# Position-gated attention: the floors move from VectorE to ScalarE, and ScalarE's order of work is changed

## The chip, the core and the metric

The kernel runs on one core of one Trainium2 chip. The metric is the device time of the whole program in microseconds, the median of the runs. The program is a small decoder of two layers; the change touches only its second stage, the self-attention of layer 1.

## The reference

Layer 1's attention is a softmax attention whose logits get a learnt term that depends on a position. The position of a key is not its index: it is a sum of gates from that key to the end, cut off at 63.

```python
def _cope(q, sim, pos_emb):
    G = jax.nn.sigmoid(sim)
    P = jnp.flip(jnp.cumsum(jnp.flip(G, axis=-1), axis=-1), axis=-1)
    P = jnp.minimum(P, T_MAX - 1)
    P_floor = jnp.floor(P)
    P_ceil_i = jnp.ceil(P).astype(jnp.int32)
    P_floor_i = P_floor.astype(jnp.int32)
    E = jnp.einsum('bnc,ct->bnt', q, pos_emb)
    E_ceil = jnp.take_along_axis(E, P_ceil_i, axis=-1)
    E_floor = jnp.take_along_axis(E, P_floor_i, axis=-1)
    w = P - P_floor
    return w * E_ceil + (1.0 - w) * E_floor
...
sim = jnp.einsum('bid,bjd->bij', q, k) * scale
sim = sim + _cope(q, sim, pos_emb)
attn = jax.nn.softmax(sim, axis=-1)
out = jnp.einsum('bij,bjd->bid', attn, v)
```

There are 32 heads (2 sequences of 16), 1,024 queries and keys in each, 64 numbers per head, and 64 position knots.

## The kernel before

The stage runs 64 equal units, two passes of 32. A unit is four tiles (UT = 4) of 128 queries of one head, so a head has two units. While a unit n is attended, the position term of unit n + 1 is encoded. Only the last 256 keys (WB) are nearly always needed before every query has reached the cap of 63; if not, `extra_blocks` runs a slow branch, which happens in 6 of the units.

Encoding one unit on VectorE (`encode`) goes so. Four scans add the gates to positions `posn`, with 64 added, so that the position's integer and its fraction lie at known bits of the float32. `low` tells which queries are below the cap. The floors come from the upper 16 bits of the float: shifted right by one and masked to 6 bits, into `floors16` (L1864). Then, for every key, a value must be fetched from a table of 64 slopes by its floor. As positions change by less than one from key to key, the kernel routes the table through six levels of halving (5 down to 0). At each level ScalarE copies the lower half (`lay`, L1776) and VectorE then overwrites with the upper half where a mask bit is set (`pick`, `copy_predicated`, L1881). The mask of a level is one bit of the window's first floor plus a ramp (`lift`); VectorE lifts levels 5 and 4 (L1872) and ScalarE levels 3, 2 and 1 (`lift_by_scalar`, L1764: eight, four and two instructions). The mask of level 0 is the floor's lowest bit, `odd` (L1904). `steps16` (L1884) is the difference of neighbouring floors, 0 or 1; it is multiplied with the routed slopes (L1912) and scanned again (L1915) to give the base of the term. The last operation of an encoding writes `slants` (L1918).

The logits of the unit before lie between these operations: `between(t)` is `logits_of(n, t)` (L2017), which adds scores in PSUM to the position term. TensorE makes the scores of the next tile (`attend`) only when the logits of the tile ahead have been read.

All engines work through orders written out by hand; there is no planner. The order of ScalarE for one unit is:

```python
lay(m, n, 5)
if n:
    halves_out(n - 1)
lift_by_scalar(n, 3)
exponential(n, 0)
lift_by_scalar(n, 2)
lay(m, n, 4)
lift_by_scalar(n, 1)
exponential(n, 1)
lay(m, n, 3)
turned(n, 0)
lay(m, n, 2)
```

`halves_out` (L1796) waits for the last matmuls of `apply`, the product with the values (L1650). `turned` (L1788) brings transposed probabilities out of PSUM. TensorE's order in the middle of a unit is: `attend` and `take_slants` of tile 2 (L1556, L1626), `apply(n, 0)`, which waits for `turned(n, 0)`, `turn(n, 1)` (eight transposes, L1637), then `attend` and `take_slants` of tile 3, whose last matmul lets `logits_of(n, 3)` start. An engine takes its own list strictly in order.

Of the kernel before, what the change touches and what calls it, by code (L numbers as in the profile page):

```python
# [30 lines left out]
P = 128  # L31
# [1305 lines left out]
CAP = OFFSET + KNOTS - 1  # L1337
FRACTION_BITS = 0x0001FFFF
OFFSET_BITS = 0x42800000


def build_attention(nc, a, keep, scratch):
    with ExitStack() as ctx:
        def sb(name, shape, dt=F32):
            return ctx.enter_context(nc.sbuf_tensor(f"at_{name}", shape, dt))
# [32 lines left out]
        routed = sb("routed", [P, 2, WB, UT])  # L1378
        passed = sb("passed", [P, WB, UT])
        carry = sb("carry", [P, UT])  # L1380
        last_floor = sb("last_floor", [P, UT])
        last_slope = sb("last_slope", [P, UT])
        last_base = sb("last_base", [P, UT])
        cope = sb("cope", [P, 2, UT, S])
# [36 lines left out]
        def flat(ap):  # L1421
            return ap.rearrange("p j t -> p (j t)")
# [103 lines left out]
        @block.gpsimd  # L1526
        def _(pool):
            nc.gpsimd.memset(one[:], 1.0).then_inc(ready, 1)
            nc.gpsimd.memset(cap[:], CAP).then_inc(ready, 1)
            for level in range(1, LEVELS):  # L1530
                h = 1 << level
                nc.gpsimd.iota(lifts[:, level - 1], pattern=[[0, WB // h], [-1, h], [0, UT]], base=h - 1,
                               channel_multiplier=0).then_inc(ready, 1)

            def fill(m):
                nc.gpsimd.memset(cope[:, m % 2, :, WB:S], 0.0).then_inc(sig["filled"], 1)  # L1536

            fill(0)
            pool.wait_ge(ready, READY)
            end_of_pass(pool, "gpsimd", 0, meet, pass_range)  # L1540
            with pool.Fori(0, passes) as i:
                for n in range(count):
                    if n:
                        pool.wait_ge(sig["logits"], UT * n)
                    fill(n + 1)
                end_of_pass(pool, "gpsimd", i + 1, meet, pass_range)
# [165 lines left out]
        def _(act):  # L1712
# [26 lines left out]
            def extra(g, gates_made):  # L1739
                def body(blk):  # L1740
# [9 lines left out]
                    if before:  # L1750
# [4 lines left out]
                extra_blocks(act, body, lambda blk: (("more_gate", EXTRA + 1 - max(blk, 2)),  # L1755
                                              ("more_tanhs", EXTRA + 1 - max(blk, 2))), g)

            def lift_by_scalar(g, level):
                if level == LIFTED_BY_SCALAR:
                    act.wait_ge(sig["floors16"], g + 1)  # L1760
                h, scale = 1 << level, float(1 << LIFTED_BY_SCALAR - level)
                starts, windows = window_starts(level)
                for r in range(h):
                    last = nc.scalar.activation(windows[:, :, r, :], starts[:, :, r, :], ACT.Copy, scale=scale,  # L1764
                                                bias=scale * (h - 1 - r))
                last.then_inc(sig["lifted"], 1)

            def lay(m, g, level):

                if level == LEVELS - 1:  # L1770
                    if g:
                        act.wait_ge(sig["encoded"], g)
                else:
                    act.wait_ge(sig["picked"], g * LEVELS + LEVELS - 1 - level)
                out, lower, _ = halves(level, slopes[:, m % 2])
                nc.scalar.copy(out, lower).then_inc(sig["laid"], 1)  # L1776
# [26 lines left out]
            gate_ahead(1, 1)  # L1803
            act.wait_ge(sig["table_out"], 2)
            lay(0, 0, 5)
            for level in reversed(range(1, LIFTED_BY_SCALAR + 1)):
                lift_by_scalar(0, level)
            for level in reversed(range(LEVELS - 1)):
# [4 lines left out]
            with act.Fori(0, passes) as i:  # L1813
                for n in range(count):
                    m = n + 1
                    lay(m, n, 5)
                    if n:
                        halves_out(n - 1)
                    lift_by_scalar(n, 3)
                    exponential(n, 0)  # L1820
                    lift_by_scalar(n, 2)
                    lay(m, n, 4)
                    lift_by_scalar(n, 1)
                    exponential(n, 1)
                    lay(m, n, 3)
                    turned(n, 0)
                    lay(m, n, 2)
                    exponential(n, 2)
                    lay(m, n, 1)
                    turned(n, 1)  # L1830
                    lay(m, n, 0)
                    turned(n, 2)
                    exponential(n, 3)
                    read_table(n + 2, n)
                    gate(n, n + 1)
                    gate_ahead(n + 2, n)
                    turned(n, 3)
                    extra(n, n + 1)
                halves_out(count - 1)
                end_of_pass(act, "scalar", i + 1, meet)  # L1840

        @block.vector
        def _(dve):
# [3 lines left out]
            def encode(m, g, made, between=lambda t: None, finish_last=lambda: None):  # L1847
# [5 lines left out]
                for t in range(UT):  # L1853
                    scan = nc.vector.tensor_tensor_scan(posn[:, :, t], gates[:, 0, t, :], caps, OFFSET, ALU.add,  # L1854
                                                        ALU.min)
                    if t < UT - 1:
# [3 lines left out]
                dve.wait_ge(sig["scanned"], g + 1)  # L1860
                nc.vector.tensor_scalar(low[:], posn[:, WB - 1, :], CAP, None, ALU.is_lt).then_inc(sig["low"], 1)  # L1861

                bits16 = flat(posn[:]).bitcast(I16).rearrange("p (n two) -> p n two", two=2)[:, :, 1]
                nc.vector.tensor_scalar(flat(floors16[:]), bits16, 1, KNOTS - 1, ALU.logical_shift_right,  # L1864
                                        ALU.bitwise_and).then_inc(sig["floors16"], 1)
                between(0)

                dve.wait_ge(sig["floors16"], g + 1)
# [6 lines left out]
                def bit(levels, value):  # L1875
                    link(nc.vector.tensor_scalar(lifted[:, levels], lifted[:, levels], value, None, ALU.bitwise_and))  # L1876

                def pick(level):
# [2 lines left out]
                    nc.vector.copy_predicated(out, mask_of(level), upper).then_inc(sig["picked"], 1)  # L1881

                lift(5)
                link.tick(nc.vector.tensor_tensor(steps16[:, 1:WB, :], floors16[:, 1:WB, :], floors16[:, 0:WB - 1, :],  # L1884
                                                  ALU.subtract))
                lift(4)
                link.sync()
                bit(slice(4, 5), 1 << 5)
                pick(5)
                bit(slice(3, 4), 1 << 4)  # L1890
                between(1)
                pick(4)
                dve.wait_ge(sig["counted"], g + 1)
                nc.vector.tensor_reduce(flags[:, 1:2], bank[0:1, 7, 0:UT], AX.X, ALU.max).then_inc(sig["flag"], 1)
                finish_last()
                dve.wait_ge(sig["lifted"], (g + 1) * LIFTED_BY_SCALAR)
                bit(slice(0, LIFTED_BY_SCALAR), 1 << LIFTED_BY_SCALAR)
                pick(3)
                between(2)
                pick(2)  # L1900
                link.tick(nc.vector.tensor_scalar(
                    flat(frac[:]).bitcast(I32), flat(posn[:]).bitcast(I32), FRACTION_BITS, OFFSET_BITS,
                    ALU.bitwise_and, ALU.bitwise_or))
                link.tick(nc.vector.tensor_scalar(odd[:], floors16[:], 1, None, ALU.bitwise_and))  # L1904
                pick(1)
                between(3)
                link.sync()
                pick(0)

                link.tick(nc.vector.tensor_tensor(passed[:, 0, :], floors16[:, 0, :], slope_rows[:, 0, :], ALU.mult))  # L1910
                dve.wait_ge(sig["picked"], (g + 1) * LEVELS)
                link(nc.vector.tensor_tensor(passed[:, 1:WB, :], steps16[:, 1:WB, :], last_routed[:, 0:WB - 1, :],  # L1912
                                             ALU.mult))
# [23 lines left out]
            def encode_more(m, g, slope_rows, gates_made, blk):  # L1937
# [7 lines left out]
                    dve.wait_ge(sig["slants"], g + 1)  # L1945
                    dve.wait_ge(sig["filled"], g + 1)
                link.tick(nc.vector.tensor_copy(carry[:], posn[:, behind - 1, :]))
                link.tick(nc.vector.tensor_copy(last_floor[:], floors16[:, behind - 1, :]))
                link.tick(nc.vector.tensor_copy(last_slope[:], last_routed[:, behind - 1, :]))
                link.tick(nc.vector.tensor_copy(last_base[:], cope[:, m % 2, :, WB - 1] if blk == 1  # L1950
                                                else base[:, :, behind - 1]))
# [16 lines left out]
                if blk < EXTRA:  # L1968
# [1 line left out]
                        sig["more_low"], 1)  # L1970
                words = flat(posn[:, every, :])
                bits16 = words.bitcast(I16).rearrange("p (n two) -> p n two", two=2)[:, :, 1]
                link.tick(nc.vector.tensor_scalar(flat(floors16[:, every, :]), bits16, 1, KNOTS - 1,
                                                  ALU.logical_shift_right, ALU.bitwise_and))
                link(nc.vector.tensor_scalar(flat(frac[:, every, :]).bitcast(I32), words.bitcast(I32),
                                             FRACTION_BITS, OFFSET_BITS, ALU.bitwise_and, ALU.bitwise_or))
                link.tick(nc.vector.tensor_tensor(steps16[:, 1:width, :], floors16[:, 1:width, :],
                                                  floors16[:, 0:width - 1, :], ALU.subtract))
                link.tick(nc.vector.tensor_tensor(last_floor[:], floors16[:, 0, :], last_floor[:], ALU.subtract))
                link(nc.vector.tensor_scalar(odd[:, every, :], floors16[:, every, :], 1, None, ALU.bitwise_and))  # L1980
                link.tick(nc.vector.tensor_tensor(passed[:, 0, :], last_floor[:], last_slope[:], ALU.mult))
                for level in reversed(range(1, LEVELS)):
                    starts, windows = window_starts(level, width)
                    link(nc.vector.tensor_copy(windows, starts))
                    link(nc.vector.tensor_tensor(lifted[:, level - 1, every, :], lifted[:, level - 1, every, :],
                                                 lifts[:, level - 1, every, :], ALU.add))
                    link(nc.vector.tensor_scalar(lifted[:, level - 1, every, :], lifted[:, level - 1, every, :],
                                                 1 << level, None, ALU.bitwise_and))
                if blk < EXTRA:
                    dve.wait_ge(sig["more_counted"], g * (EXTRA - 1) + blk)  # L1990
                    nc.vector.tensor_reduce(flags[:, blk + 1:blk + 2], bank[0:1, 7, 0:UT], AX.X, ALU.max).then_inc(
# [592 lines left out]
```

## Time and profile before

| | |
|---|---|
| median of 3 runs | 3070.97 us (3068.44 to 3073.59) |
| profiled execution, its own time | 3071.84 us |
| span of the profiled execution | 3069.9 us |
| VectorE busy over the span | 2326.5 us, 76% |
| TensorE matmul busy | 2425.7 us, 79% |
| ScalarE busy | 1817.8 us, 59% |
| mean granted TensorE clock | 0.927 of full speed |
| attention stage | from about 798 to 2625 us |
| one ordinary unit | 26.1 to 26.5 us |
| one unit with a slow branch | 42.4 to 44.6 us |

In the profile, a timeline row gives the start of a group of instructions, how long the group lasted, its engine, line and operation, what it writes and reads, and how often it occurs. In brackets stands the idle time of the engine ahead of it, and what ended that. Instructions of one engine overlap a little, so what matters for a queue is the time from the start of one to the start of the next.

### The profile page before, as it was taken

The page shows a single profiled execution, that of the slowest core. Times are in us where ns is not written, and L with a number is a line of the kernel's source. Part 1 is how long each engine was busy: PE and PEld are TensorE (multiplying, and loading weights), DVE is VectorE, ACT ScalarE, POOL GpSimd, SP SyncE. Part 2 cuts the span into 40 slices and gives each one's busy share as a digit, 9 for nine tenths or more (in the row PEclk, how much of TensorE's full clock was granted, in tenths as well). Part 3 has the DMA queues.
Part 4 walks back from the last instruction along what each step waited for, and adds up shares of the span by engine and source line. Part 5 has one row for each costly group of instructions (what it writes and reads, how often), then busy time and mean ns, then how long its engine had stood idle before and what let it go on. Part 6 is the DMA issues. An engine that isn't in the chain of part 4 may idle for free. (4 is left out here: it accounts for less than half of the span.)

```text
span 3069.9 us, 45831 instructions
## 1 busy us (share of the span) xinstructions
PE 2425.7 (79%) x17404; PEld 1724.8 (56%) x17428; DVE 2326.5 (76%) x3832; ACT 1817.8 (59%) x3118; POOL 225.9 (7%) x143
## 2 busy tenths in 40 slices
PE   4899999996388688668888688888868866699998
PEld 3677777783255455445555455555535534466766
DVE  3455555554599999999999799999999999254454
ACT  1344444442488688668888688888868857211111
POOL 0000000000201110001111011111101100000000
PEclk8999999997699899889999899999989988899999
DMA  3022221113511112111212112121211211623220
GB/s 133 1 62 63 63 62 48 43 49 94 92 28 39 35 28 48 26 25 28 48 28 48 27 28 48 28 48 28 48 26 27 48 25 28 162 63 91 59 81 7
DMA packets 297807, 150.82 MB, mean 49 GB/s; under 512 B 200257, under 2 KB 289474, under 8 KB 297154
## 3 DMA queue, kind: packets, MB, share of 16 engines
q1 hardware_dynamic: 297410, 146.05, 20.3%
q8 instruction: 186, 3.05, 0.4%
q14 instruction: 211, 1.73, 0.2%
HBM read 99.88 MB, written 46.14 MB: 48 GB/s over the span
## 5 line engine op out<-in xcount | busy, mean ns | idle before, releaser
L1556 PE MATMUL banks_at<-at_k,at_q 128*128 128x512 bf16 (+2 forms) x3126 | 567.8, 320 | 120.4 <-DVE at_minus_top L2017 119.2
L1556 PEld LDWEIGHTS banks_at<-at_k,at_q 128*128 128x128 bf16 x3126 | 246.8, 101 | 300.0 <-DVE at_minus_top L2017 130.2
L1776 ACT COPY at_routed<-at_routed 128x1024 f32<-128x1024 f32 x325 | 339.2, 1044 | 122.5 <-DVE at_routed L1881 116.9
L1650 PEld LDWEIGHTS banks_at<-at_probs_t,at_v 128*64 128x64 f32 x4096 | 218.3, 136 | 276.7 <-ACT at_probs_t L1788 207.4
L1650 PE MATMUL banks_at<-at_probs_t,at_v 128*64 128x128 f32 x4096 | 280.1, 279 | 114.0 <-ACT at_probs_t L1788 114.0
L1881 DVE COPY_PREDICATED at_routed<-at_lifted,at_routed 128x1024 f32<-128x1024 int16 x260 | 342.6, 1318 | 20.1 <-ACT at_routed L1776 17.0
L1626 PE MATMUL banks_at<-at_slants,keep_ident 128*128 128x256 f32 x514 | 279.7, 633 | 71.8 <-DVE at_slants L1918 71.8
L2017 DVE CUSTOM_DVE_ANT_0 at_logits<-banks_at,at_cope 128x1024 f32<-128x1024 f32 x256 | 311.0, 1215 | 2.2
L1637 PE MATMUL banks_at<-keep_ident,at_logits 128*128 128x128 f32 x2048 | 295.5, 290 | 0.0
L1781 ACT ACTIVATE at_logits<-at_logits,at_minus_top 128x1024 f32<-128x1024 f32 x256 | 292.5, 1143 | 4.1
L1536 POOL MEMSET at_cope<- 128x3072 f32 x65 | 173.1, 2663 | 1633.8 <-DVE at_minus_top L2017 1557.5
L1764 ACT ACTIVATE at_lifted<-at_floors 128x128 int16<-128x128 int16 (+2 forms) x910 | 271.2, 373 | 33.6 <-DVE at_floors L1864 33.6
L1788 ACT COPY at_probs_t<-banks_at 128x1024 f32<-128x1024 f32 x256 | 258.0, 1008 | 44.3 <-PE banks_at L1637 44.3
L1637 PEld LDWEIGHTS banks_at<-keep_ident,at_logits 128*128 128x128 f32 x2048 | 244.2, 149 | 62.9 <-issue 50.1
L1854 DVE TENSOR_TENSOR_SCAN at_posn<-at_gates,at_cap 128x256 f32<-128x256 f32 x260 | 158.5, 674 | 40.8 <-issue 17.2
L1915 DVE TENSOR_TENSOR_SCAN at_cope<-at_one,at_slopes,at_passed 128x256 f32<-128x256 f32 x260 | 174.3, 732 | 2.3
L1626 PEld LDWEIGHTS banks_at<-at_slants,keep_ident 128*128 128x128 f32 x514 | 102.1, 209 | 121.5 <-DVE at_slants L1918 87.5
L1776 ACT COPY at_routed<-at_slopes 128x1024 f32<-128x1024 f32 x65 | 68.1, 1048 | 122.1 <-DVEq L1921 100.8
L1585 PE MATMUL banks_at<-at_low,at_one 128*1 128x4 f32 x130 | 12.4, 166 | 150.9 <-DVE at_low L1861 150.9
L1876 DVE TENSOR_SCALAR at_lifted<-at_lifted 128x1024 int16<-128x1024 int16 (+1 forms) x195 | 116.2, 596 | 2.3
L931 ACT ACTIVATE l_lmat<-banks_l,l_minus_cum 128x128 f32<-128x128 f32 x256 | 72.8, 371 | 60.0 <-PE banks_l L649 44.5
L1125 DVE TENSOR_TENSOR l_lmat<-l_lmat,banks_l 128x512 f32<-128x512 f32 x64 | 43.9, 686 | 73.9 <-ACT l_lmat L931 50.4
(313 smaller groups left out, 4158.1 us busy)
## 6 DMA issues: line engine op xcount, KB each, us to landing
at_k<-scratch_k SPq DMA_DIRECT2D x36, 384.0 KB, 5.1
scratch_q<-l_q SPq DMA_DIRECT2D x16, 768.0 KB, 5.9
scratch_k<-l_k SPq DMA_DIRECT2D x16, 768.0 KB, 5.2
l_w<-in_L_ffn_w SPq DMA_DIRECT2D x16, 704.0 KB, 6.1
at_q<-scratch_q SPq DMA_DIRECT2D x72, 128.0 KB, 3.0
at_q<-scratch_q SPq DMA_DIRECT2D x36, 256.0 KB, 3.9
at_k<-scratch_k SPq DMA_DIRECT2D x36, 256.0 KB, 5.8
at_v<-scratch_v SPq DMA_DIRECT2D x36, 256.0 KB, 6.0
```

What stands on the lines that cost most here:

```text
L1536: nc.gpsimd.memset(cope[:, m % 2, :, WB:S], 0.0).then_inc(sig["filled"], 1)
L1556: last = nc.tensor.matmul(out, q[:, slot, tile, query_part, :], keys(key_part), start=(step == 0), stop=(step == len(PRODUCTS) - 1))
L1626: nc.tensor.matmul(bank[:, 2, 0:WB], ident[:], slants[:, m % 2, :, t], start=False, stop=False)
L1637: last = nc.tensor.transpose(bank[:, 4 + m // 4, (m % 4) * P:(m % 4 + 1) * P], logits[:, done % 2, m * P:(m + 1) * P], ident[:])
L1650: last = nc.tensor.matmul(bank[half:half + DH, 6, t * P:(t + 1) * P], v[:, slot, m, :], probs_t[:, done % 2, m * P:(m + 1) * P], start=(m ...
L1764: last = nc.scalar.activation(windows[:, :, r, :], starts[:, :, r, :], ACT.Copy, scale=scale, bias=scale * (h - 1 - r))
L1776: nc.scalar.copy(out, lower).then_inc(sig["laid"], 1)
L1781: nc.scalar.activation(logits[:, done % 2, :], logits[:, done % 2, :], ACT.Exp, scale=-1.0, bias=minus_top[:, n % 2, t:t + 1], accum_out=t ...
L1788: nc.scalar.copy(probs_t[:, done % 2, :], bank[:, 4:6, :].rearrange("p n c -> p (n c)")).then_inc(sig["turned_out"], 1)
L1881: nc.vector.copy_predicated(out, mask_of(level), upper).then_inc(sig["picked"], 1)
L1915: link.tick(nc.vector.tensor_tensor_scan(cope[:, m % 2, t, 0:WB], ones, passed[:, :, t], slope_rows[:, KNOTS - 1, t:t + 1], ALU.mult, ALU. ...
L2017: nc.vector.tensor_tensor_reduce(logits[:, done % 2, :], bank[:, 2:4, :].rearrange("p n c -> p (n c)"), cope[:, n % 2, t, :], -1.0, 3.0e38 ...
```

## The change

ScalarE now makes `floors16`, in one activation ahead of its lifts, with `Copy` and a bias that takes off the known upper bits. What it writes is twice the floor plus the half bit, as the shift is gone; masks, ramps and biases are doubled to fit. `odd` gets a shift ahead of its mask and moves forward, behind `finish_last`. `steps16` is now the comparison of neighbouring `odd` (positions rise by less than one per key, so a step of the floor is a change of parity), and moves to where `odd` was. In ScalarE's list, `lay` of level 4 moves ahead of the lift of level 2, and `lay` of level 3 ahead of the second exponential. The slow branch gets the same edits with as many instructions as before.

```diff
+OFFSET_WORD = OFFSET_BITS >> 16
...
-                nc.gpsimd.iota(lifts[:, level - 1], pattern=[[0, WB // h], [-1, h], [0, UT]], base=h - 1,
+                nc.gpsimd.iota(lifts[:, level - 1], pattern=[[0, WB // h], [-2, h], [0, UT]], base=2 * (h - 1),
...
+            def floors(g):
+
+                act.wait_ge(sig["scanned"], g + 1)
+                if g:
+                    act.wait_ge(sig["encoded"], g)
+                words = flat(posn[:]).bitcast(I16).rearrange("p (n two) -> p n two", two=2)[:, :, 1]
+                nc.scalar.activation(flat(floors16[:]), words, ACT.Copy, scale=1.0, bias=-float(OFFSET_WORD)).then_inc(
+                    sig["floors16"], 1)
...
-                                                bias=scale * (h - 1 - r))
+                                                bias=2 * scale * (h - 1 - r))
...
                     lay(m, n, 5)
                     if n:
                         halves_out(n - 1)
+                    floors(n)
                     lift_by_scalar(n, 3)
                     exponential(n, 0)
+                    lay(m, n, 4)
                     lift_by_scalar(n, 2)
-                    lay(m, n, 4)
                     lift_by_scalar(n, 1)
+                    lay(m, n, 3)
                     exponential(n, 1)
-                    lay(m, n, 3)
                     turned(n, 0)
...
-                bits16 = flat(posn[:]).bitcast(I16).rearrange("p (n two) -> p n two", two=2)[:, :, 1]
-                nc.vector.tensor_scalar(flat(floors16[:]), bits16, 1, KNOTS - 1, ALU.logical_shift_right,
-                                        ALU.bitwise_and).then_inc(sig["floors16"], 1)
...
                 lift(5)
-                link.tick(nc.vector.tensor_tensor(steps16[:, 1:WB, :], floors16[:, 1:WB, :], floors16[:, 0:WB - 1, :],
-                                                  ALU.subtract))
                 lift(4)
                 link.sync()
-                bit(slice(4, 5), 1 << 5)
+                bit(slice(4, 5), 2 << 5)
...
                 finish_last()
+                link.tick(nc.vector.tensor_scalar(odd[:], floors16[:], 1, 1, ALU.logical_shift_right, ALU.bitwise_and))
...
-                link.tick(nc.vector.tensor_scalar(odd[:], floors16[:], 1, None, ALU.bitwise_and))
+                link.tick(nc.vector.tensor_tensor(steps16[:, 1:WB, :], odd[:, 1:WB, :], odd[:, 0:WB - 1, :],
+                                                  ALU.not_equal))
                 pick(1)
...
-                link.tick(nc.vector.tensor_tensor(passed[:, 0, :], floors16[:, 0, :], slope_rows[:, 0, :], ALU.mult))
+                link.tick(nc.vector.tensor_tensor(passed[:, 0, :], odd[:, 0, :], slope_rows[:, 0, :], ALU.mult))
```

## Rows read from the trace of the kernel before

**Rows 1.** The page's busy times by engine, whole span.
```profile
PE 2425.7 (79%) x17404; PEld 1724.8 (56%) x17428; DVE 2326.5 (76%) x3832; ACT 1817.8 (59%) x3118; POOL 225.9 (7%) x143
```

**Rows 2.** Groups of VectorE by line and shape, attention stage: count, busy us, mean ns.
```profile
L1864 DVE TENSOR_SCALAR at_floors<-at_posn 128x1024 int16<-128x1024 int16 x65 | 44.6, 686 | 0.0
...
L1904 DVE TENSOR_SCALAR at_odd<-at_floors 128x1024 int16<-128x1024 int16 x64 | 26.8, 419 | 0.0
```

**Rows 3.** VectorE's timeline, one unit, and the floors of a later unit.
```profile
1504.88 0.69 DVE L1864 TENSOR_SCALAR at_floors<-at_posn 128x1024 int16<-128x1024 int16 x1
1505.48 1.22 DVE L2017 CUSTOM_DVE_ANT_0 at_logits<-banks_at,at_cope 128x1024 f32<-128x1024 f32 x1
...
1506.63 0.69 DVE L1872 TENSOR_TENSOR at_lifted<-at_floors,at_lifts 128x1024 int16<-128x1024 int16 x1
...
1509.01 1.32 DVE L1881 COPY_PREDICATED at_routed<-at_lifted,at_slopes 128x1024 f32<-128x1024 int16 x1
...
1517.05 1.33 DVE L1881 COPY_PREDICATED at_routed<-at_lifted,at_routed 128x1024 f32<-128x1024 int16 x1
1518.27 0.68 DVE L1901 TENSOR_SCALAR at_frac<-at_posn 128x1024 int32<-128x1024 int32 x1
...
1519.50 1.31 DVE L1881 COPY_PREDICATED at_routed<-at_lifted,at_routed 128x1024 f32<-128x1024 int16 x1 [0.21 <-ACT at_routed L1776]
1520.70 1.21 DVE L2017 CUSTOM_DVE_ANT_0 at_logits<-banks_at,at_cope 128x1024 f32<-128x1024 f32 x1
...
2021.27 0.69 DVE L1864 TENSOR_SCALAR at_floors<-at_posn 128x1024 int16<-128x1024 int16 x1
```

**Rows 4.** ScalarE's timeline, the same unit and the same later one.
```profile
1504.84 0.58 ACT L1796 COPY at_halves_t<-banks_at 128x512 f32<-128x512 f32 x1 [1.25 <-PE banks_at L1650]
...
1508.35 1.32 ACT L1764 ACTIVATE at_lifted<-at_floors 128x256 int16<-128x256 int16 x4
1510.37 1.05 ACT L1776 COPY at_routed<-at_routed 128x1024 f32<-128x1024 f32 x1 [0.69 <-DVE at_routed L1881]
1511.32 1.15 ACT L1764 ACTIVATE at_lifted<-at_floors 128x512 int16<-128x512 int16 x2
1512.37 1.14 ACT L1781 ACTIVATE at_logits<-at_logits,at_minus_top 128x1024 f32<-128x1024 f32 x1
...
1513.50 1.03 ACT L1776 COPY at_routed<-at_routed 128x1024 f32<-128x1024 f32 x1
1514.43 1.00 ACT L1788 COPY at_probs_t<-banks_at 128x1024 f32<-128x1024 f32 x1
...
2020.94 0.58 ACT L1796 COPY at_halves_t<-banks_at 128x512 f32<-128x512 f32 x1 [1.24 <-PE banks_at L1650]
```

**Rows 5.** TensorE's timeline, the same unit.
```profile
1506.77 1.25 PE L1556 MATMUL banks_at<-at_k,at_q 128*128 128x512 bf16 x5 [1.45 <-DVE at_minus_top L2017]
...
1513.93 0.40 PE L1556 MATMUL banks_at<-at_k,at_q 128*128 128x512 bf16 x1
1515.49 1.09 PE L1650 MATMUL banks_at<-at_probs_t,at_v 128*64 128x128 f32 x16 [1.16 <-ACT at_probs_t L1788]
1516.52 1.10 PE L1637 MATMUL banks_at<-keep_ident,at_logits 128*128 128x128 f32 x8
...
1519.41 0.40 PE L1556 MATMUL banks_at<-at_k,at_q 128*128 128x512 bf16 x1
```

**Rows 6.** Windows inside the first and last of 33 clock falls; the granted clock is PEclk.
```profile
core 0: us, PE busy (x) PEld busy (x) DVE busy (x) ACT busy (x) POOL busy (x), PEclk, DMA share, GB/s
853.90:857.10 3.20, 3.20 (x9) 1.54 (x8) 3.13 (x5) 2.65 (x8) 0.00 (x0) 0.50 0.02 5
2601.50:2604.50 3.00, 3.00 (x11) 2.21 (x10) 2.90 (x6) 2.31 (x7) 0.00 (x0) 0.50 0.00 0
```

**Rows 7.** TensorE's timeline around the last of these falls.
```profile
2600.59 1.60 PE L1556 MATMUL banks_at<-at_k,at_q 128*128 128x512 bf16 x5 [1.45 <-DVE at_minus_top L2017]
...
2602.89 0.61 PE L1556 MATMUL banks_at<-at_k,at_q 128*128 128x512 bf16 x1
2603.29 1.77 PE L1637 MATMUL banks_at<-keep_ident,at_logits 128*128 128x128 f32 x8
```

More of the change, by code:

```diff
@@ L1380, in build_attention @@
         carry = sb("carry", [P, UT])
-        last_floor = sb("last_floor", [P, UT])
+        last_odd = sb("last_odd", [P, UT])
         last_slope = sb("last_slope", [P, UT])
@@ L1805, in _ @@
             lay(0, 0, 5)
+            floors(0)
             for level in reversed(range(1, LIFTED_BY_SCALAR + 1)):
@@ L1883, in encode @@
                 lift(5)
-                link.tick(nc.vector.tensor_tensor(steps16[:, 1:WB, :], floors16[:, 1:WB, :], floors16[:, 0:WB - 1, :],
-                                                  ALU.subtract))
                 lift(4)
                 link.sync()
-                bit(slice(4, 5), 1 << 5)
+                bit(slice(4, 5), 2 << 5)
                 pick(5)
-                bit(slice(3, 4), 1 << 4)
+                bit(slice(3, 4), 2 << 4)
                 between(1)
@@ L1895, in encode @@
                 finish_last()
+                link.tick(nc.vector.tensor_scalar(odd[:], floors16[:], 1, 1, ALU.logical_shift_right, ALU.bitwise_and))
                 dve.wait_ge(sig["lifted"], (g + 1) * LIFTED_BY_SCALAR)
-                bit(slice(0, LIFTED_BY_SCALAR), 1 << LIFTED_BY_SCALAR)
+                bit(slice(0, LIFTED_BY_SCALAR), 2 << LIFTED_BY_SCALAR)
                 pick(3)
@@ L1947, in encode_more @@
                 link.tick(nc.vector.tensor_copy(carry[:], posn[:, behind - 1, :]))
-                link.tick(nc.vector.tensor_copy(last_floor[:], floors16[:, behind - 1, :]))
+                link.tick(nc.vector.tensor_copy(last_odd[:], odd[:, behind - 1, :]))
                 link.tick(nc.vector.tensor_copy(last_slope[:], last_routed[:, behind - 1, :]))
@@ L1972, in encode_more @@
                 bits16 = words.bitcast(I16).rearrange("p (n two) -> p n two", two=2)[:, :, 1]
-                link.tick(nc.vector.tensor_scalar(flat(floors16[:, every, :]), bits16, 1, KNOTS - 1,
-                                                  ALU.logical_shift_right, ALU.bitwise_and))
+                link.tick(nc.vector.tensor_scalar(flat(floors16[:, every, :]), bits16, 2 * KNOTS - 1, None,
+                                                  ALU.bitwise_and))
                 link(nc.vector.tensor_scalar(flat(frac[:, every, :]).bitcast(I32), words.bitcast(I32),
                                              FRACTION_BITS, OFFSET_BITS, ALU.bitwise_and, ALU.bitwise_or))
[L1977 to L1981, printed above, removed]
+                link(nc.vector.tensor_scalar(odd[:, every, :], floors16[:, every, :], 1, 1, ALU.logical_shift_right,
+                                             ALU.bitwise_and))
+                link.tick(nc.vector.tensor_tensor(steps16[:, 1:width, :], odd[:, 1:width, :], odd[:, 0:width - 1, :],
+                                                  ALU.not_equal))
+                link(nc.vector.tensor_tensor(last_odd[:], odd[:, 0, :], last_odd[:], ALU.not_equal))
+                link.tick(nc.vector.tensor_tensor(passed[:, 0, :], last_odd[:], last_slope[:], ALU.mult))
                 for level in reversed(range(1, LEVELS)):
@@ L1987, in encode_more @@
                     link(nc.vector.tensor_scalar(lifted[:, level - 1, every, :], lifted[:, level - 1, every, :],
-                                                 1 << level, None, ALU.bitwise_and))
+                                                 2 << level, None, ALU.bitwise_and))
                 if blk < EXTRA:
```

## The prediction

> **What bounds the kernel now.** I read the page's busy times first [rows 1], then the groups of VectorE [rows 2], then the timelines of all three engines through one unit [rows 3 to 5], and last the granted clock [rows 6, 7]. Over the span no engine is full [rows 1], but that mixes three stages. In the unit shown, VectorE has next to no idle: from the floors at 1504.88 on, the reader sees one short wait, 0.21 us ahead of the pick of level 1 [rows 3]. ScalarE waits here and there (0.69 us ahead of its lay of level 4, 1.25 us ahead of `halves_out`) [rows 4], TensorE waits often [rows 5]. So VectorE's queue sets a unit's length of 26.1 to 26.5 us. All below is worked out in the clock of this unit.
>
> **What is taken off VectorE.** The floors last 686 ns [rows 2], and hold the queue 0.60 us from start to start (1504.88 to 1505.48) [rows 3]. `steps16` has the shape of the lift at 1506.63 (0.69 us, so again 0.60 in the queue) [rows 3]. Moved behind the fraction (L1901), it takes the place of `odd`. Between the start of pick 2 and that of pick 1 lie 2.45 us (1517.05 to 1519.50), set by the lay in between, which waits for pick 2 [rows 3]. Into them go the pick (1.22), the fraction (0.60) and now the steps (0.60), 2.42 in all: hidden. `odd` moves ahead of pick 3, 419 ns [rows 2], some 0.35 in the queue. No row has a 16-bit operation with two steps and packed data; bounds are the 419 ns of one step and the 686 ns of the floors, which had two steps and a strided source [rows 2]. I take 419, as it reads packed data. It lies in slack worked out below, so the 0.27 between the ends costs nothing. The comparison in place of a subtraction has no row either; I take 0.69, the bound above comes under the rivals. Left to itself VectorE would reach pick 2 earlier by 0.60 + 0.60 - 0.35 = 0.85 us.
>
> **What ScalarE gives back.** Its floors are a copy of 1,024 elements; the two lifts of 512 take 1.15 together and a copy of 1,024 takes 1.05 [rows 4]. I take 1.05; bounds 0.95 and 1.15. It can't start when the scans end, as `halves_out` is ahead of it and waits for TensorE. That starts at 1504.84 and lasts 0.58, and successors on ScalarE start some 0.09 before the end of the one ahead, so: floors from 1505.33 to 1506.38. VectorE's lift of level 5 starts at 1506.41 in place of 1506.63, where logits 0 (now at 1504.88) would have let it start at 1506.03. Of 0.60 taken away 0.38 turns into a wait. In the later unit shown, the scans ended later against `halves_out` (0.33 us between the two starts at 2020.94 and 2021.27, against 0.04) [rows 3, 4], and the same working gives 0.51 earlier instead of 0.22.
>
> The Trainium skill ("ScalarE: Activation LUTs", Rules for kernel authors) gives plain adds and multiplies to VectorE, not to ScalarE. By that rule the floors would stay at 0.60 us in VectorE's queue; by the rows they cost 0.38 of waiting in this unit, so rule and trace differ here by 0.22 us a unit, in favour of the change.
>
> Then the steps are gone: pick 5 starts at 1509.01 - 0.22 - 0.60 = 1508.19. From here ScalarE's new order is the chain. Lay 4 follows 1.36 after (1509.01 to 1510.37) at 1509.55; ScalarE is free by then, as lift 3 and exponential 0 come 0.80 later than before and before they ended at 1508.35 [rows 4]. Then, each from start to start: lay 0.95 (1510.37 to 1511.32), the four lifts of level 2 1.23, the two of level 1 1.05, lay 3 0.93, exponential 1.13, `turned` 0 0.93 [rows 4], and lay 2 with its 1.05 and 0.05 of signal. That gives `turned` 0 at 1514.84, lay 2 at 1515.77 and pick 2 at 1516.87, against 1517.05: 0.18 earlier, not 0.85. In the later unit it is 0.47. I read the two starts in the same way in all units: the advance runs from 0.18 to 0.57, mean 0.33. Times 64: 21 us saved, if nothing else happened.
>
> **What is late next.** `turned` 0 now lies behind lay 3 and exponential 1: it ends at 1515.84 in place of 1515.43. TensorE, meanwhile, is early: it makes tile 2's scores when logits 1 are read, 0.82 earlier. Today it ends them at 1514.33 and idles 1.16 us until `apply` at 1515.49 [rows 5]. Changed, it ends at 1513.51 and `apply` starts at 1515.90: 2.39 us idle. Scores of tile 3 end at 1519.81 today, so at 1520.22 then, and logits 3 would start at 1516.87 + 2.45 + 1.20 = 1520.52. Slack is 0.30 us. While TensorE's clock stays up, that is enough.
>
> What the rows tell of the clock: ahead of the scores at 1506.77, TensorE idles 1.45 us and, but for the two tiny matmuls of the count, nearly 2 us in all [rows 5]. Of 56 ordinary units, 33 have their clock at half (1.2 GHz) right behind that idle time; the windows are inside the first and last of them [rows 6]. Behind the idle 1.16 us there is none. In the changed unit the idle time at the first place shrinks by 0.60, so those falls should go, at no gain: what lies there is covered by VectorE. They should come instead behind the 2.39 us, where the work down to tile 3's scores has only 0.30 of slack. What a fall costs: scores 1.60 in place of 1.25, last matmul 0.61 for 0.40, transposes 1.77 for 1.10 [rows 5, 7], together 1.23 us. Bounds: the transposes' 0.67 alone, and 1.92 if the scores double. Less the slack: 0.93 us of new waiting of VectorE ahead of logits 3 (0.37 to 1.62). How many units: not fewer than 33 in 56 (38 of 64), as the idle time is longer than the one that does it now, not more than 64. I take 47, between the two. 47 x 0.93 = 44 us.
>
> **Sum.** -21 + 44 = +23 us. The profiled execution has 3071.84 us of its own, 0.87 over the median of 3070.97; its span is 1.9 shorter than its time. So 3095 by its time, 3094 for the median. The prologue's one encoding waits for ScalarE too, under 1 us. The slow branch keeps its instructions and sizes: 0, exact but for the same two open costs in 6 units. The other edits (doubled ramps and biases, `last_odd`, the first column's product with `odd`) change values and no size: 0. No DMA moves.
>
> **The rivals.**
> *The clock falls cost nothing (ends faster).* If the clock doesn't fall behind the 2.39 us, or it costs no more than the slack of 0.30, the 21 us stay: 3050. For it: it is a longer idle time in another place, and no row shows this place. Against it: a shorter one does it in more than half of the units. The point that decides: at 0.93 us each, 23 fallen units use up the 21 us; below that the kernel is faster.
> *Few falls, both cancel.* Around 20 to 26 falls: within 6 us of before, 3071.
> *ScalarE's chain is shorter than I add it up.* If the 0.38 wait and the 0.28 at pick 2 vanish, pick 2 comes up to 0.80 earlier, 64 x 0.8 = 51 us: 3020. Against it: every term is a start in the trace.
> *The comparison runs slower.* L1912's kind, one element a time, would be about 1.2 us against 0.69. That doesn't fit into the 2.45 us and delays pick 1 by 0.5 us, 32 us in all: about 3082 without falls. Nothing speaks for it but that no row has the operation.
>
> **How the numbers follow.** Clock falls into the slack: 0.57, at 3094. With 38 falls it gives 3085, with 64 falls 3110; with 47 falls at the bounds of their cost 3067 and 3126. I take 3075 to 3118 as this case's own range, as both costs at their ends are less likely than the middle. No cost from the clock: 0.27 (3050, 3042 to 3060). Cancelling: 0.07. Shorter chain: 0.05. Slower comparison: 0.04. Within 0.2% (6 us) is what a measurement of this kernel can't tell from no change. Faster: 0.27 + 0.05 = 0.32. Same: 0.07. Slower: 0.57 + 0.04 = 0.61. The two large cases lie on either side and each holds over 0.2, so the range spans both: 3042 to 3118.
>
> **What the profile would show.** Right: VectorE's floors gone; ahead of lift 5 a wait of 0.1 to 0.4 us for ScalarE; pick 2 about 12.0 us after `low`, waiting for lay 2; TensorE idle about 2.4 us ahead of `apply(n, 0)`, full clock ahead of logits 1; the clock at half behind that idle time in most units, and VectorE waiting 0.5 to 1.5 us ahead of logits 3 for the scores. Wrong: a clock that stays up there; units of 25.9 us throughout; transposes and scores that last as long as now in that place; steps much over 0.69; floors on ScalarE away from 1.05.

## The result, and the profile after

The changed kernel takes 3110.39 us (median of 4 runs, 3104.88 to 3113.52) against 3072.26 us for the kernel before on the same chip (4 runs): a ratio of 1.0130, 95% interval 1.0113 to 1.0147. It is 38 us slower. The prediction was 3094 with a range of 3042 to 3118, and slower as the likeliest sign. The profiled execution took 3104.88 us, with a span of 3102.8; it is the fastest of the four, 5.5 us under their median.

First the page of the changed kernel, busy times by engine, and from its costliest groups the logits and the scans; the last numbers are the idle time ahead of the group and what ended it.

```profile
PE 2475.2 (80%) x17428; PEld 1744.7 (56%) x17428; DVE 2295.8 (74%) x3767; ACT 1872.6 (60%) x3183; POOL 225.8 (7%) x143
...
L2027 DVE CUSTOM_DVE_ANT_0 at_logits<-banks_at,at_cope 128x1024 f32<-128x1024 f32 x256 | 312.4, 1220 | 73.6 <-PE banks_at L1557 68.0
...
L1866 DVE TENSOR_TENSOR_SCAN at_posn<-at_gates,at_cap 128x256 f32<-128x256 f32 x260 | 158.5, 676 | 35.3 <-issue 13.8
```

VectorE does less than before [rows 1], by 31 us, and the program is longer: work was taken off the busiest queue and came back as waiting. The group of the logits now has 73.6 us of idle time ahead of it, 68.0 of it ended by the scores of TensorE. In the kernel before this group had 2.2, and the scans had 40.8 where they now have 35.3:

```profile
L2017 DVE CUSTOM_DVE_ANT_0 at_logits<-banks_at,at_cope 128x1024 f32<-128x1024 f32 x256 | 311.0, 1215 | 2.2
...
L1854 DVE TENSOR_TENSOR_SCAN at_posn<-at_gates,at_cap 128x256 f32<-128x256 f32 x260 | 158.5, 674 | 40.8 <-issue 17.2
```

Next VectorE's timeline in one unit of the changed kernel, which answers to [rows 3].

```profile
1519.72 1.23 DVE L2027 CUSTOM_DVE_ANT_0 at_logits<-banks_at,at_cope 128x1024 f32<-128x1024 f32 x1
...
1521.16 1.29 DVE L1881 TENSOR_TENSOR at_lifted<-at_floors,at_lifts 128x1024 int16<-128x1024 int16 x2 [0.20 <-ACT at_floors L1765]
...
1522.95 1.31 DVE L1890 COPY_PREDICATED at_routed<-at_lifted,at_slopes 128x1024 f32<-128x1024 int16 x1
...
1527.55 0.42 DVE L1903 TENSOR_SCALAR at_odd<-at_floors 128x1024 int16<-128x1024 int16 x1
...
1531.58 1.33 DVE L1890 COPY_PREDICATED at_routed<-at_lifted,at_routed 128x1024 f32<-128x1024 int16 x1 [0.30 <-ACT at_routed L1786]
1532.81 0.67 DVE L1909 TENSOR_SCALAR at_frac<-at_posn 128x1024 int32<-128x1024 int32 x1
1533.40 0.67 DVE L1912 TENSOR_TENSOR at_steps<-at_odd 128x1020 int16<-128x1020 int16 x1
1534.02 1.31 DVE L1890 COPY_PREDICATED at_routed<-at_lifted,at_routed 128x1024 f32<-128x1024 int16 x1
1536.67 1.23 DVE L2027 CUSTOM_DVE_ANT_0 at_logits<-banks_at,at_cope 128x1024 f32<-128x1024 f32 x1 [1.34 <-PE banks_at L1557]
```

The reader is to see three waits where one was: 0.20 us for ScalarE's floors, 0.30 for its lay ahead of pick 2, and the large one, 1.34 us ahead of logits 3. The two-step `odd` lasts 0.42 and the comparison 0.67, as their one-step and subtracting forms did.

ScalarE's timeline of the same unit, answering to [rows 4]:

```profile
1519.59 0.59 ACT L1806 COPY at_halves_t<-banks_at 128x512 f32<-128x512 f32 x1 [0.95 <-PE banks_at L1651]
1520.07 1.06 ACT L1765 ACTIVATE at_floors<-at_posn 128x1024 int16<-128x1024 int16 x1
...
1527.53 1.03 ACT L1786 COPY at_routed<-at_routed 128x1024 f32<-128x1024 f32 x1
1528.46 1.14 ACT L1791 ACTIVATE at_logits<-at_logits,at_minus_top 128x1024 f32<-128x1024 f32 x1
...
1529.61 0.99 ACT L1798 COPY at_probs_t<-banks_at 128x1024 f32<-128x1024 f32 x1
```

The floors start behind `halves_out` and last 1.06; `turned` 0 (the last row) comes behind lay 3 and exponential 1 and ends at 1530.60 (1529.61 + 0.99), which is what TensorE waits for.

TensorE's timeline of an earlier unit of the same kernel in which the clock did not fall, and then of the same unit as above; both answer to [rows 5]. Under them, windows inside both stretches, with the granted clock (PEclk) third from the end.

```profile
970.34 1.09 PE L1651 MATMUL banks_at<-at_probs_t,at_v 128*64 128x128 f32 x16 [2.39 <-ACT at_probs_t L1798]
971.36 1.09 PE L1638 MATMUL banks_at<-keep_ident,at_logits 128*128 128x128 f32 x8
972.29 1.24 PE L1557 MATMUL banks_at<-at_k,at_q 128*128 128x512 bf16 x5
...
974.26 0.40 PE L1557 MATMUL banks_at<-at_k,at_q 128*128 128x512 bf16 x1
...
1530.65 1.09 PE L1651 MATMUL banks_at<-at_probs_t,at_v 128*64 128x128 f32 x16 [2.39 <-ACT at_probs_t L1798]
1531.67 1.94 PE L1638 MATMUL banks_at<-keep_ident,at_logits 128*128 128x128 f32 x8
1533.41 2.11 PE L1557 MATMUL banks_at<-at_k,at_q 128*128 128x512 bf16 x5
1535.36 1.06 PE L1627 MATMUL banks_at<-at_slants,keep_ident 128*128 128x256 f32 x2
1536.24 0.40 PE L1557 MATMUL banks_at<-at_k,at_q 128*128 128x512 bf16 x1
```

```profile
core 0: us, PE busy (x) PEld busy (x) DVE busy (x) ACT busy (x) POOL busy (x), PEclk, DMA share, GB/s
1531.70:1534.90 3.20, 3.20 (x14) 2.25 (x13) 3.20 (x4) 2.94 (x4) 0.00 (x0) 0.51 0.96 224
970.00:973.00 3.00, 2.66 (x28) 2.13 (x29) 2.81 (x4) 2.74 (x5) 0.00 (x0) 1.00 0.00 0
...
862.80:866.00 3.20, 3.20 (x12) 2.23 (x13) 3.20 (x4) 2.89 (x4) 0.00 (x0) 0.50 0.00 0
1639.20:1642.40 3.20, 3.11 (x30) 2.43 (x31) 2.90 (x5) 2.93 (x5) 0.00 (x0) 1.00 1.01 234
```

Both units have the same idle time of 2.39 us, as added up in the prediction. In the later one the clock is at half (1.2 GHz), the transposes last 1.94 for 1.09 and the scores 2.11 for 1.24, and the last matmul starts 5.59 us after `apply` did. In the earlier one, at full clock (2.4 GHz), it is 3.92 us, and logits 3 of that unit follow pick 1 without a wait. The pair tells the clock from the order of the work inside one execution. The first two windows also differ in what the DMAs move. The last two, of two more units with the usual idle time (2.39 and 2.38 us), have it the other way round: the clock is at half with no transfers, and at full with a DMA share of 1.01. So transfers are not what tells the units apart.

In the changed kernel 53 of the 64 units have such a fall; the other 11 have no fall in that place and no such wait. In the 53, logits 3 start 1.36 us later behind pick 1 on the mean than in the 11, counted from start to start. (The idle time in the brackets comes to 0.10 less, as instructions overlap.) All waits ahead of logits 3 below are counted in this way. The 33 falls of the kernel before, at the head of a unit, are all gone. Eight longer stretches at half clock (17 us and more), which start in the slow branches or at the start of a pass, stand in every one of these kernels and are not counted.

### The profile page after: what moved, and what is told of

It is laid out like the page before. It is cut to its first block and busy times, and to the rows that moved or that the text cites. A ratio compares the mean times of both kernels' runs of the same rounds, so it can differ in the third digit from the quotient of the medians.

```text
span 3102.8 us, 45917 instructions
## 1 busy us (share of the span) xinstructions
PE 2475.2 (80%) x17428; PEld 1744.7 (56%) x17428; DVE 2295.8 (74%) x3767; ACT 1872.6 (60%) x3183; POOL 225.8 (7%) x143
## 5 line engine op out<-in xcount | busy, mean ns | idle before, releaser
L1651 PE MATMUL banks_at<-at_probs_t,at_v 128*64 128x128 f32 x4096 | 299.6, 292 | 147.6 <-ACT at_probs_t L1798 147.5
L1651 PEld LDWEIGHTS banks_at<-at_probs_t,at_v 128*64 128x64 f32 x4096 | 232.6, 143 | 306.7 <-ACT at_probs_t L1798 202.4
L2027 DVE CUSTOM_DVE_ANT_0 at_logits<-banks_at,at_cope 128x1024 f32<-128x1024 f32 x256 | 312.4, 1220 | 73.6 <-PE banks_at L1557 68.0
L1638 PE MATMUL banks_at<-keep_ident,at_logits 128*128 128x128 f32 x2048 | 322.6, 308 | 33.7 <-ACT at_logits L1791 33.7
L1638 PEld LDWEIGHTS banks_at<-keep_ident,at_logits 128*128 128x128 f32 x2048 | 256.4, 157 | 116.7 <-ACT at_logits L1791 74.5
L1774 ACT ACTIVATE at_lifted<-at_floors 128x128 int16<-128x128 int16 (+2 forms) x910 | 264.9, 372 | 2.1
L1866 DVE TENSOR_TENSOR_SCAN at_posn<-at_gates,at_cap 128x256 f32<-128x256 f32 x260 | 158.5, 676 | 35.3 <-issue 13.8
```

Of the source, the lines that this page charges most:

```text
L1638: last = nc.tensor.transpose(bank[:, 4 + m // 4, (m % 4) * P:(m % 4 + 1) * P], logits[:, done % 2, m * P:(m + 1) * P], ident[:])
L1651: last = nc.tensor.matmul(bank[half:half + DH, 6, t * P:(t + 1) * P], v[:, slot, m, :], probs_t[:, done % 2, m * P:(m + 1) * P], start=(m ...
L2027: nc.vector.tensor_tensor_reduce(logits[:, done % 2, :], bank[:, 2:4, :].rearrange("p n c -> p (n c)"), cope[:, n % 2, t, :], -1.0, 3.0e38 ...
```

## The experiments

Each ratio is to runs of the kernel before that were taken along with the experiment: their median is 3068.67 us for the first four experiments and 3070.24 us for the last four. Counts of falls and waits are of the one profiled execution of each kernel, over its 64 units.

**1. `turned` 0 ahead of the second exponential.**

```diff
                     lay(m, n, 3)
-                    exponential(n, 1)
                     turned(n, 0)
+                    exponential(n, 1)
```

> The changed kernel with one swap in ScalarE's list: turned 0 ahead of the second exponential. Theory (clock): turned 0 ends 1.13 us earlier, TensorE's idle time ahead of apply 0 shrinks from 2.39 to about 1.26 us, the clock stays at full there in nearly all units, VectorE's wait ahead of logits 3 goes, units of about 25.9 us: 3048 to 3056 us, faster than both kernels. Rival (the wait comes from ScalarE's load and not from the clock): the second exponential is 0.9 us later, transposes and scores behind it as well, and the time stays within 10 us of the changed kernel, 3100 to 3115 us.

Measured: 3045.33 us, ratio 0.9926 (0.9912 to 0.9939). A swap of two neighbours in one list takes 65 us off the changed kernel, 3 us more than the expected span allows. TensorE's timeline in one unit, with the idle time ahead of `apply`, and VectorE's logits 3:

```profile
1434.78 1.09 PE L1651 MATMUL banks_at<-at_probs_t,at_v 128*64 128x128 f32 x16 [1.25 <-ACT at_probs_t L1798]
1435.92 1.09 PE L1638 MATMUL banks_at<-keep_ident,at_logits 128*128 128x128 f32 x8
1436.85 1.24 PE L1557 MATMUL banks_at<-at_k,at_q 128*128 128x512 bf16 x5
...
1440.47 1.21 DVE L2027 CUSTOM_DVE_ANT_0 at_logits<-banks_at,at_cope 128x1024 f32<-128x1024 f32 x1
```

No unit has a fall in that place, and none waits ahead of logits 3. The swap also starts `apply` earlier, though, so by itself it doesn't tell the clock from the earlier start. Experiment 3 does.

**2. ScalarE's old order, with the floors added.**

```diff
                     exponential(n, 0)
-                    lay(m, n, 4)
                     lift_by_scalar(n, 2)
+                    lay(m, n, 4)
                     lift_by_scalar(n, 1)
-                    lay(m, n, 3)
                     exponential(n, 1)
+                    lay(m, n, 3)
                     turned(n, 0)
```

> The changed kernel with ScalarE's list in its old order (only the floors added). Theory: turned 0 is back at its old place, tile 2's scores still end 0.8 us earlier than in the kernel before, so the idle time is near 2.0 us, and the clock falls in more than half of the units. Slack ahead of logits 3 is near 0.7 us, so a fall costs 0.6 to 0.9 us; pick 2 starts about as late as in the kernel before: 3085 to 3105 us, slower than before, faster than the changed kernel. Rival (the moved lays are at fault, with no part for the clock): the time of the kernel before, 3068 to 3076 us.

Measured: 3081.39 us, ratio 1.0043 (1.0029 to 1.0056), 4 us under the span expected. The rival, the time of the kernel before, is out: the interval lies above 1. One unit with a fall, TensorE and then VectorE:

```profile
1413.48 1.98 PE L1651 MATMUL banks_at<-at_probs_t,at_v 128*64 128x128 f32 x16 [1.98 <-ACT at_probs_t L1798]
1415.39 1.81 PE L1638 MATMUL banks_at<-keep_ident,at_logits 128*128 128x128 f32 x8
...
1419.43 1.23 DVE L2027 CUSTOM_DVE_ANT_0 at_logits<-banks_at,at_cope 128x1024 f32<-128x1024 f32 x1 [0.63 <-PE banks_at L1557]
```

The idle time is 1.98 us, 35 units have a fall, and the mean wait ahead of logits 3 is 0.72 us, 25 us in all. It is half of the changed kernel's because the slack is larger: in units without a fall the scores of tile 3 end 0.92 us ahead of logits 3, against 0.28 in the changed kernel. So the changed kernel would have been slower with the old order too: what starts it is that TensorE's work of tile 2 is early while what it waits for isn't. The moved lays made the idle time longer and took the slack.

**3. Work added into the idle time.** The order is the changed kernel's; TensorE gets ten matmuls per unit whose result nobody reads. The wait for `flag` ahead of them orders them against VectorE's read of bank 7.

```diff
+            def keep_busy(m):
+
+                slot, u = units[m]
+                for _ in range(10):
+                    nc.tensor.matmul(bank[:, 7, WB:2 * WB], q[:, slot, u * UT, 0, :], k[:, slot, 0:WB // P, 0, :],
+                                     start=True, stop=True)
...
+                        if t == 1:
+                            pe.wait_ge(sig["flag"], n + 1)
+                            keep_busy(n)
                         if t:
                             apply(n, t - 1)
```

> The changed kernel with ten more matmuls (128x256, bf16, nobody reads what they write) on TensorE in each unit, ahead of its wait for turned 0; ScalarE and VectorE as in the changed kernel. Theory: with about 1.1 us of the idle time filled the clock stays at full, and the time falls to 3048 to 3060 us although TensorE has more work. Rival (the wait ahead of logits 3 comes from the order of the work): the added matmuls change nothing or add a little, 3108 to 3130 us.

Measured: 3045.14 us, ratio 0.9924 (0.9910 to 0.9937). The added matmuls (first row) lie in the idle time; `apply` starts no earlier than in the changed kernel, as `turned` 0 still lets it go:

```profile
1485.78 1.25 PE L1635 MATMUL banks_at<-at_k,at_q 128*128 128x256 bf16 x10
1488.31 1.09 PE L1658 MATMUL banks_at<-at_probs_t,at_v 128*64 128x128 f32 x16 [1.29 <-ACT at_probs_t L1808]
1489.34 1.09 PE L1645 MATMUL banks_at<-keep_ident,at_logits 128*128 128x128 f32 x8
```

No unit has a fall in that place. 640 more matmuls, and 65 us less, again 3 us below the expected span. No other engine's list is changed, and the added wait for `flag` stands in experiment 8 too, where falls remain. So the clock fall behind the idle time is the cause of the loss, and not ScalarE's load or the order as such.

**4. The same matmuls in the kernel before**, ahead of `count_low`, where its own falls are.

```diff
+                    keep_busy(n)
                     count_low(n)
```

> The kernel before with the same ten matmuls in each unit, at the start of the unit, ahead of count_low, where its 33 clock falls follow the idle time. Theory: the falls go, and as VectorE covers that stretch the time doesn't change: 3066 to 3078 us. Rival (falls cost wherever they are): 33 falls of 1.2 us go, 3030 to 3040 us.

Measured: 3071.70 us, ratio 1.0007 (0.9997 to 1.0017). The count of falls goes from 33 to 0, and the time stays; VectorE's idle time ahead of its logits is 2.2 us in all, with the falls and without. There the late scores are covered by VectorE, which is what the prediction costed at no gain.

**5. The floors back on VectorE**, with all else of the change.

```diff
+                bits16 = flat(posn[:]).bitcast(I16).rearrange("p (n two) -> p n two", two=2)[:, :, 1]
+                nc.vector.tensor_scalar(flat(floors16[:]), bits16, 2 * KNOTS - 1, None,
+                                        ALU.bitwise_and).then_inc(sig["floors16"], 1)
...
-                    floors(n)
```

> The changed kernel with the floors back on VectorE (one operation of the same size); parity steps, doubled values and ScalarE's new order stay. Theory: level 5's lift starts 0.22 us later than in the changed kernel in most units (0.33 on the mean over all units, counting those where the wait is shorter), the idle time of 2.39 us stays, and so do the falls: 3120 to 3138 us. Rival (the 1.05 us on ScalarE is part of what made the kernel slower): faster than the changed kernel, under 3105 us.

Measured: 3138.47 us, ratio 1.0227 (1.0209 to 1.0245). That is 28 us more than the changed kernel, by the medians, and just above the expected span. Pick 2 starts 0.31 us later after `low` on the mean, 20 us in 64 units. 57 units have a fall in that place, not 53, which adds 4 us of waiting. Idle time ahead of the scans, 40.3 us against 35.3, adds 5. The floors on ScalarE made the kernel faster, not slower.

**6. Floors on VectorE and `turned` 0 first**, the two edits of 5 and 1 together.

> Floors back on VectorE and turned 0 ahead of the second exponential: no falls, and without the floors' move. Against the run with turned 0 first and the floors on ScalarE (3045 us) this gives the worth of the floors' move alone. Theory: 21 us by the sum of the prediction, so 3060 to 3072 us. Rival (the floors' move is worth nothing, the swap gave it all): 3040 to 3050 us.

Measured: 3070.01 us, ratio 0.9998 (0.9990 to 1.0007). Against experiment 1 the floors' move is worth 25 us by the medians, 22 by the ratios. That no clock fall is left, as expected, missed: no unit has one ahead of logits 3, but 35 have one at their head, as 33 had in the kernel before, and there again they cost nothing. With no late falls and no move, the parity steps and the moved lays come to nothing: steps leave VectorE's queue, and ScalarE's chain between pick 5 and pick 2 gives the same time back (pick 2 starts 12.30 us after `low` on the mean, against 12.29 in the kernel before).

**7. Floors also ahead of `halves_out`**, on top of experiment 1.

```diff
                     lay(m, n, 5)
+                    floors(n)
                     if n:
                         halves_out(n - 1)
-                    floors(n)
```

> The changed kernel with turned 0 ahead of the second exponential and with the floors ahead of halves_out in ScalarE's list. Theory: the wait of 0.2 to 0.4 us ahead of level 5's lift is the time the floors stand behind halves_out, which waits for TensorE; ahead of it they are done before logits 0, the wait goes, and a mean of 0.24 us a unit is gained on 3045 us: 3026 to 3036 us. Rival (the wait is ScalarE's own duration and not its place): no gain, 3040 to 3050 us.

Measured: 3033.12 us, ratio 0.9883 (0.9866 to 0.9899). ScalarE and then VectorE in one unit:

```profile
1514.82 1.06 ACT L1765 ACTIVATE at_floors<-at_posn 128x1024 int16<-128x1024 int16 x1 [1.13 <-DVE at_posn L1866]
1515.79 0.57 ACT L1806 COPY at_halves_t<-banks_at 128x512 f32<-128x512 f32 x1
...
1515.08 1.23 DVE L2027 CUSTOM_DVE_ANT_0 at_logits<-banks_at,at_cope 128x1024 f32<-128x1024 f32 x1
...
1516.22 1.29 DVE L1881 TENSOR_TENSOR at_lifted<-at_floors,at_lifts 128x1024 int16<-128x1024 int16 x2
```

The floors wait for the scans alone, and level 5's lift follows logits 0 without idle time. It starts 0.19 us earlier on the mean than in experiment 1 (0.24 was expected), which is 12 us in 64 units. This beats the kernel before by 37 us (1.2%).

**8. Half the added work**, five matmuls in place of ten.

> The changed kernel with five added matmuls in place of ten, so idle time near 1.8 us ahead of apply 0. Theory: that is near the idle time which in the kernel before was followed by a fall in about half of the units; the falls become fewer, not none: 20 to 40 of 64, 3065 to 3100 us. Rival (any added work there keeps the clock up): as with ten, 3041 to 3050 us.

Measured: 3090.50 us, ratio 1.0059 (1.0041 to 1.0077). One unit, at full clock:

```profile
1502.14 0.71 PE L1635 MATMUL banks_at<-at_k,at_q 128*128 128x256 bf16 x5
1504.69 1.09 PE L1658 MATMUL banks_at<-at_probs_t,at_v 128*64 128x128 f32 x16 [1.84 <-ACT at_probs_t L1808]
```

1.84 us of idle time are left, 35 units have a fall, and the waits ahead of logits 3 come to 48.5 us, 1.39 us each. So with half the added work fewer units fall, and each fall costs what it did.

## Why the prediction was right, and where it was off

**Floors off VectorE, a wait back.** Right. The lift of level 5 starts 1.53 us after `low` on the mean of all units against 1.82 before. The floors last 1.06 on ScalarE (taken: 1.05).

**The chain to pick 2.** Right: pick 2 starts 11.97 us after `low` on the mean against 12.29, 0.32 earlier, where 0.33 was summed. The 64 units give 21 us.

**Steps and parities at no cost.** Right: 0.67 and 0.42 us, and pick 1 still starts 2.45 us after pick 2. The rival of the slow comparison is out.

**The idle time ahead of `apply`.** Right: 2.38 or 2.39 us in 56 of the 64 units.

**The falls.** Right in kind: they go at the head of the unit and come behind the longer idle time. In number 53 where 47 were taken, inside the bounds of 38 and 64. The lower bound rests on a miscount: the 33 falls are those of all 64 units, three of them in units with a slow branch, and not of the 56 ordinary ones. It should have been 33, which moves the middle by less than 2 falls.

**The price of a fall: mis-sized.** This is the step that missed. The term was 0.93 us of waiting (1.23 less the slack of 0.30). It measured 1.36. The 1.23 came from one fall at the head of a unit [rows 7], which had begun only partway through the scores, and in which part of the slow time went over `take_slants`, which lasts the same at either clock (1.09 in a stretch at half, 1.06 at full). In the new place the transposes (1.94 for 1.09) and the scores (2.11 for 1.24) lie in it nearly whole: 1.72 us, less the slack 1.4. In other units the fall starts with `apply`, which then takes up to 1.98 us for 1.09, and ends in the scores. Over all 53, the scores of tile 3 end 5.92 us after the start of `apply` on the mean, against 4.32 in the 11, 1.60 later; the slack is 0.28.

**The sum.** From the first `low` to the last it is 1800.2 us before and 1839.5 after, +39.3. The terms measured: -21 for pick 2, and 53 x 1.36 = 72 of waiting, where 44 was written. Two small ones were not in the sum: once logits 3 are late, pick 0 no longer waits behind them for its lay (1.15 us from logits 3 to pick 0 in place of 1.29, 53 x 0.14 = 7), and idle time ahead of the scans is less (35.3 against 40.8, 5 us). -21 + 72 - 7 - 5 = +39. So 28 us too little for the falls, and 12 us of gain left out elsewhere: 16 us between 3094 and 3110. That the second error took back 12 of the 28 us is luck.

These terms are of the two profiled executions. As whole programs those differ by 33.0 us (3071.84 and 3104.88), as what lies outside the first and last `low` was 6 us shorter in the changed kernel's. The other three executions were longer, at a mean clock of 0.918 or 0.919 against 0.921; how many falls they had is not on record.

The 5 us ahead of the scans belong to the floors' move: that idle time is 40.3 to 40.8 us in the four kernels with the floors on VectorE (the kernel before, experiments 4, 5 and 6) and 35.0 to 36.3 in the six with them on ScalarE. It is why the move is worth 25 us and not the 21 of the sum, and most of why experiments 1 and 3 came out under their spans.

**The rivals.** The case in which falls cost nothing would have come out as experiments 1 and 3 did, 3045 (written: 3050). The shorter chain is out as a forecast, but its half, the 0.38 us wait for the floors, could be had by the order of experiment 7. The move of the floors by itself is worth 25 us (experiments 1 and 6), though the operation lasts 1.06 us on ScalarE for 0.69 on VectorE, as VectorE's queue was the full one. The Trainium skill's rule ("ScalarE: Activation LUTs", Rules for kernel authors) gives plain adds and multiplies to VectorE. The two durations agree with it, and the time of the kernel goes the other way.

Left open: why an idle time of one length is followed by a fall in some units and not in others, and why the floors' move shortens the idle time ahead of the scans. Neither was tried.

## What to carry to other kernels

When an edit makes one producer of a waiting engine earlier and the other later, the idle time between them grows by both; look there for TensorE's clock, and for the slack of what comes right behind. A cheap test is to fill the idle time with matmuls that nobody reads: if the kernel gets faster with more work, it was the clock, as here, and then a reorder that shortens the idle time is the lasting cure. Work handed to a less busy engine should also be placed by what that engine waits for ahead of it, as 12 us here hung on one line.

## What the runs showed of the hardware

What a fall costs depended on the slack behind it: 33 falls removed in experiment 4 gave no time, 53 removed in experiment 3 gave 65 us, and a fall cost 1.36 us behind a slack of 0.28 and 0.72 behind one of 0.92 (the changed kernel, experiment 2). An idle time of at most 1.30 us ahead of `apply` was followed by a fall in none of 64 units (the kernel before, experiments 1 and 3), one of 1.83 to 1.85 us in 34 of 56 (experiment 8), one of 1.97 to 1.99 us in 35 of 55 (experiment 2), and one of 2.38 or 2.39 us in 50 of 56 (the changed kernel) and 49 of 49 (experiment 5). And not all float32 matmuls slow down alike: the transposes took 1.94 us for 1.09, `apply` 1.98 for 1.09 in experiment 2, and the two 128x256 matmuls of `take_slants` 1.09 for 1.06.
